# A decoder layer on one core: weight rounding on ScalarE, expert weight splits on VectorE, end sums ahead of end norms

## The edit

Loads, rounding, splits and order.

Two things move at the start: the attention weights are loaded ahead of all but the first sequence and the norm weights, each with a semaphore of its own, and three of them (wv, wg, wo) get their scaling and rounding on ScalarE and two clipping passes on VectorE in place of three passes there. A projection waits for its own weight alone. All 27 low parts of the expert weights are made on VectorE. At the end, the norms are a generator of their own (`end`), so that the sums of later groups can stand ahead of them, and half of the last scaling is on VectorE. `PLAN`, the planned times that set the order of all engines, is new throughout (not shown); in it the last router matmul stands at 480.01 in place of 493.55.

```diff
 # sync
+            load_x(0)
+            e.dma_start(norm_w[:], ...)
             e.dma_start(ident[:], ...)
             ...
-            for b in range(B):
-                e.dma_start(x[:, b * NT:(b + 1) * NT, :], ...)
-            w.wait_ge(*prep_v.at(0, "int6"))
+            for j in range(7):
+                w.wait_ge(ld_raw[j], 16)
+            load_x(1)
+            ...
+            for b in range(2, B):
+                load_x(b)
+            w.wait_ge(*prep_v.at(0, "int5"))
             for n, W in (("xWkT", xWkT), ...):
 # scalar
+                for j in (2, 4, 5):
+                    yield
+                    src = raw(order[j], w_raw)
+                    w.wait_ge(*prep_v.at(0, "scale"))
+                    e.activation(src, src, ACT.Identity, bias=round_c[:, 0:1], scale=w_scale[:, j:j + 1])
 # vector, start
-                w.wait_ge(ld_wbit, 112)
-                for j, n in enumerate(order):
-                    e.tensor_reduce(w_sums[:, j:j + 1], raw(n, w_raw), AX.X, ALU.add, apply_absolute_value=True)
+                for j in (3, 0, 1, 6, 2, 4, 5):
+                    yield
+                    w.wait_ge(ld_raw[j], 16)
+                    e.tensor_reduce(w_sums[0:src.shape[0], j:j + 1], src, AX.X, ALU.add, apply_absolute_value=True)
-                for j, n in enumerate(order + ["wgk2"]):
+                for j in (3, 0, 1, 6):
                     e.tensor_scalar(src, src, s, 1.0, ALU.mult, ALU.min)
                     e.tensor_scalar(src, src, -1.0, ROUND, ALU.max, ALU.add)
                     e.tensor_scalar(dst, src, ROUND, None, ALU.subtract)
+                for j in (2, 4, 5):
+                    w.wait_ge(*prep_a.at(0, f"rd{j}"))
+                    e.tensor_scalar(dst, src, ROUND, 1.0, ALU.subtract, ALU.min)
+                    e.tensor_scalar(dst, dst, -1.0, None, ALU.max)
 # expert weight parts
+        T_W = 437.64 + 1.0
+        STEP_W = 1.6
 # scalar
-            def weights():
+            def splits():
                 for q in range(SRC):
-                    yield
+                    yield T_W + STEP_W * q
                     w.wait_ge(ld_w[q // 3], 48)
                     if q >= 2:
-                        w.wait_ge(*(w_v if q - 2 < W_DVE else w_g).at(0, f"lo{q - 2}"))
+                        w.wait_ge(*w_v.at(0, f"lo{q - 2}"))
                     e.activation(split_of(q, HI), raw_w[q], ACT.Copy)
 # vector (gpsimd's weights() is gone)
-                for q in range(W_DVE):
-                    yield
+                for q in range(SRC):
+                    yield T_W + STEP_W * q + 1.5
                     w.wait_ge(*w_a.at(0, f"hi{q}"))
                     e.tensor_tensor(split_of(q, LO), raw_w[q], split_of(q, HI), ALU.subtract)
 # vector, end: leaves final(), which makes the sums
+            def end():
+                for g in range(TILES // GF):
                     yield T_G[g] + 2.0
                     w.wait_ge(*fin_a.at(g, "rs"))
                     newton(...)
                     e.scalar_tensor_tensor(st[:, 8:12], mv[:, :, 0], -1.0, st[:, 12:16], ALU.mult, ALU.mult)
+                    for v in range(2, GF):
+                        e.tensor_scalar(xu, xu, mv[:, v, 0:1], st[:, 12 + v:13 + v], ALU.subtract, ALU.mult)
 # scalar, end
-                    for v in range(GF):
+                    for v in range(2):
                         e.activation(xu, xu, ACT.Identity, bias=..., scale=...)
```

More of the change, by code:

```diff
@@ L113 @@
-        "cross": [[98.58, 100.35, 103.28, 105, 106.97, 108.94, 114.98, 117.37, 119.69, 123.86, 129.51, 139.28, 145.24],
[7 rows of a table removed]
[L121 to L129, removed]
[16 rows of a table removed]
+        "prep": [14.52],
@@ new lines @@
+        "context": [38.33, 43.59, 44.63, 49.06, 50.09, 52.44, 54.84, 57.15, 59.52, 60.15],
+        "turn": [[28.33, 29.31, 32.86, 33.78, 34.72],
+                 [61.11, 61.57, 62.73, 63.18, 64.13],
+                 [89.2, 89.93, 93.57, 94.61, 95.73],
+                 [137.38, 139.21, 145.84, 146.43, 147.46],
+                 [189.68, 195.51, 196.55, 197.13, 197.95],
+                 [237.99, 238.45, 241.71, 245.46, 247.44],
+                 [289.94, 295.61, 298.18, 300.37, 300.83],
+                 [334.62, 340.07, 341.11, 341.69, 348.68]],
@@ new lines @@
+        "project": [[35.64, 36.58, 37.46, 40.58, 41.44, 42.72, 43.16, 46.19, 48.11],
[7 rows of a table added]
+        "levels": [[42.13, 54.26, 56.56, 58.93, 62.14, 64.8, 69.28, 71.52, 73.3],
[7 rows of a table added]
+        "outputs": [[75.71, 76.68, 84.38, 85.3, 86.25, 87.17],
+                    [122, 123.94, 138.3, 140.13, 141, 143.26],
+                    [181.89, 182.86, 192.97, 193.67, 194.38, 195.08],
+                    [229.23, 231.17, 242.42, 243.13, 243.83, 244.53],
+                    [280.01, 281.95, 293.67, 294.37, 295.07, 296.08],
+                    [326.83, 327.8, 337.54, 338.23, 338.95, 339.64],
+                    [368.29, 370.89, 380.23, 380.92, 381.63, 382.32],
+                    [413.56, 415.49, 427.34, 427.96, 428.91, 429.5]],
@@ new lines @@
+        "cross": [[95.14, 96.46, 99.39, 101.1, 103.08, 105.18, 108.28, 110.44, 112.77, 118.24, 127.4, 130.55, 141.43],
[7 rows of a table added]
+        "router": [[151.26, 152.75],
+                   [199.52, 201.88],
+                   [246.85, 248.48],
+                   [297.6, 298.91],
+                   [342.68, 343.99],
+                   [385.09, 386.92],
+                   [432.02, 433.64],
+                   [478.28, 480.01]],
+        "warm": [45.76, 46.42, 46.64, 46.85, 47.06, 47.28, 47.49, 47.7, 51.87, 63.64, 66.4, 67.76, 69.57, 69.78, 69.99, 70.2, 70.42,
[17 rows of a table added]
@@ L190 @@
-        "outputs": [[80.76, 82.7, 83.67, 87.3, 87.99, 90.6, 91.3, 95.27, 97.44],
[7 rows of a table removed]
-        "cross": [[99.7, 115.69, 119.05, 119.54, 122.63, 123.11, 127.83, 128.32, 134.53, 135.01, 143.21, 149.37, 151.11],
[7 rows of a table removed]
-        "router": [[153.92, 157.27],
-                   [204.07, 206.22],
-                   [259.13, 261.27],
-                   [303.72, 305.87],
-                   [348.61, 350.85],
-                   [392.44, 394.59],
-                   [445.11, 447.25],
-                   [492.89, 495.11]],
@@ L214 @@
-        "weights": [449.04, 450, 454.73, 456.71, 458.67, 462.44, 465.26, 466.22, 468.15, 470.9, 471.86, 474.19, 476.41, 478.81, 480.84, 483.06, 485.28, 487.5, 489.71, 491.93, 494.15, 496.37, 498.59, 500.8, 503.02, 505.24, 507.46],
+        "prep": [9, 16.19, 17.32, 18.45],
+        "context": [38, 40.82, 47.44, 48.45, 51.29, 52.29, 54.37, 56.91, 59.44],
+        "quantise": [[6.8, 7.2, 7.93, 27.19, 28.18, 29.16, 30.15, 31.14],
[7 rows of a table added]
+        "turn": [[32.12, 32.71, 33.98, 34.9, 35.84],
+                 [61.78, 62.36, 63.39, 63.98, 64.79],
+                 [92.83, 93.42, 94.99, 96.71, 97.3],
+                 [145.11, 145.69, 146.72, 147.31, 148.24],
+                 [195.81, 196.4, 197.21, 197.8, 200.12],
+                 [240.98, 244.73, 246.7, 248.24, 248.83],
+                 [297.45, 299.11, 300.1, 301.04, 302.61],
+                 [340.37, 340.96, 344.93, 345.64, 349.34]],
@@ new lines @@
+        "project": [[39.13, 39.64, 40.14, 41.83, 42.42, 43.35, 45.27, 47.18],
[7 rows of a table added]
+        "gates": [[49.46, 52.85],
+                  [80.74, 84.94],
+                  [131.68, 141.79],
+                  [189.88, 195.27],
+                  [226.35, 232.78],
+                  [290.98, 295.93],
+                  [334.84, 339.49],
+                  [377.53, 382.17]],
+        "levels": [[70.81, 71.37, 72.65, 75.06],
+                   [110.29, 110.86, 113.11, 117.17],
+                   [174.91, 175.47, 177.73, 180.47],
+                   [220.26, 220.83, 223.08, 225.82],
+                   [267.35, 267.92, 271.26, 277],
+                   [319.85, 320.42, 322.67, 325.41],
+                   [361.31, 361.87, 364.13, 366.99],
+                   [405.24, 405.81, 408.06, 410.8]],
@@ new lines @@
+        "outputs": [[77.66, 79.44, 80.4, 83.53, 84.23, 85.51, 86.42, 90.11, 94],
[7 rows of a table added]
+        "cross": [[95.8, 110.01, 112.14, 112.62, 115.62, 116.11, 122.21, 122.7, 129.21, 129.7, 137.58, 146.38, 150.12],
[7 rows of a table added]
+        "router": [[152.09, 154.24],
+                   [200.7, 203.44],
+                   [247.74, 252.12],
+                   [298.26, 300.68],
+                   [343.34, 345.52],
+                   [386.05, 388.48],
+                   [432.98, 435.13],
+                   [479.36, 481.58]],
@@ L235 @@
-        "gates": [[55.89, 57.43],
-                  [97.57, 99.09],
-                  [154.05, 155.95],
-                  [194.29, 198.18],
-                  [228.07, 236.78],
-                  [282.69, 286.47],
-                  [327.7, 332.94],
-                  [380.88, 384.67]],
```

(197 more changed lines are left out.)

76 lines of the change are left out of this document (7 added, 69 removed), and 187 rows, old and new, of the table PLAN.

## The program it belongs to

```python
# x: (8, 256, 256) f32, ctx: (8, 77, 256)
def bitlinear(x, norm_w, w):              # weights and activations rounded
    xn = rmsnorm(x, norm_w)
    s = 127 / max|xn| per row;  xq = clip(round(xn * s), -128, 127) / s
    t = 1 / mean|w|;            wq = clip(round(w * t), -1, 1) / t
    return xq @ wq.T
# 1. gated linear attention, 4 heads, q k v g gk by bitlinear, then bitlinear(o * silu(g), wo)
x = layernorm(x + gla(x))
# 2. cross attention on ctx, 16 heads
x = layernorm(x + xattn(x, ctx))
# 3. a shared expert and 8 routed ones, top 2 of 8 for every row
h_e = silu(x @ w1[e].T) * (x @ w3[e].T);  y_e = h_e @ w2[e].T
x = layernorm(x + y_shared + sum_e combine[e] * y_e)
```

## The kernel as it stood

| | before |
|---|---|
| median of 3 runs | 807.75 us (803.22 to 809.32) |
| the profiled execution | 808.92 us, span 807.0 us |
| TensorE matmul busy | 688.9 us (85%) |
| VectorE busy | 481.3 us (60%) |
| ScalarE busy | 432.4 us (54%) |
| GpSimd busy | 271.7 us (34%) |
| mean granted TensorE clock | 0.927 |
| chain that ended last | TensorE 61%, VectorE 20%, ScalarE 11%, DMA 2% |

### Its profile

How to read it: one execution, slowest core, us unless ns; L and a number is a source line. 1 busy time by engine, 2 the same in 40 slices (tenths; PEclk the granted TensorE clock), 3 DMA queues, 4 the chain that set the end, 5 groups by cost and what they waited for, 6 DMA issues and landing times.

```text
span 807.0 us, 19913 instructions
## 1 busy us (share of the span) xinstructions
PE 688.9 (85%) x8027; PEld 464.0 (57%) x8027; DVE 481.3 (60%) x1237; ACT 432.4 (54%) x892; POOL 271.7 (34%) x243
## 2 busy tenths in 40 slices
PE   0258799898899999999888999878999999999960
PEld 0225566566566565666556654765666666667840
DVE  2974767696877868684653655583434333343766
ACT  1456777958777686856432455622444434443333
POOL 4310331213113040101005759482444444431760
PEclk9979889998899999999976979789999999999985
DMA  7079920000000000000001795010111111211342
GB/s 264 0 222 358 351 90 3 2 2 2 2 2 3 2 2 3 2 2 3 2 2 53 248 387 198 1 53 7 60 60 61 60 61 53 63 44 34 105 124 78
DMA packets 48709, 61.90 MB, mean 77 GB/s; under 512 B 5938, under 2 KB 39568, under 8 KB 48621
## 3 DMA queue, kind: packets, MB, share of 16 engines
q1 hardware_dynamic: 41756, 45.00, 16.4%
q0 software_dynamic: 4944, 13.51, 5.5%
q10 hardware_dynamic: 1920, 2.13, 0.8%
HBM read 31.53 MB, written 29.10 MB: 75 GB/s over the span
## 4 chain that ended last, share of the span: by engine, by line
PE 61%; DVE 20%; ACT 11%; issue 3%; DMA 2%; SPq 1%; ACTq 1%; DVEq 0%
PE psum L1166 13%; PE psum L1188 6%; PE psum L1023 4%; PE psum L1110 4%; PE psum L802 3%; PE psum L926 2%; PE psum L1002 2%; PE psum L1126 2%; PE psum L1176 2%; PE psum L1045 2%; PE psum L1026 2%; PE psum L989 2%; DVE late L1757 2%; PE psum L955 2%; DMA late<-in_wgk2T 1%
## 5 line engine op out<-in xcount | busy, mean ns | idle before, releaser
L1166 PE MATMUL psum<-early,late 128*128 x468 | 107.4, 379 | 0.6 <-issue 0.6
L712 POOL TENSOR_TENSOR early<-x,early 128x512 f32<-128x512 f32 x40 | 51.6, 1307 | 109.8 <-PE psum L855 103.0
L773 POOL TENSOR_TENSOR late<-late 128x512 bf16<-128x512 f32 x39 | 42.5, 1090 | 110.6 <-ACT late L1488 110.6
L721 POOL TENSOR_TENSOR early<-early 128x512 f32<-128x512 f32 x16 | 18.5, 1161 | 170.0 <-DVE early L1714 169.9
L1166 PEld LDWEIGHTS psum<-early,late 128*128 128x128 bf16 x468 | 45.8, 98 | 47.4 <-issue 1.1
L802 PE MATMUL psum<-late,ident_bf 125*128 125x512 bf16 x249 | 69.0, 398 | 1.5 <-DVE x L1739 1.5
L1975 DVE TENSOR_TENSOR late<-late,psum 128x512 f32<-128x512 f32 x39 | 26.9, 689 | 63.6 <-PE psum L1166 60.8
L1188 PE MATMUL psum<-early,late 128*128 x468 | 57.5, 273 | 0.0
L1488 ACT ACTIVATE late<-late 128x512 bf16<-128x512 f32 x39 | 24.6, 630 | 56.1 <-DVE late L1975 56.1
L1677 DVE TENSOR_TENSOR early<-early 128x512 f32<-128x512 f32 x56 | 42.0, 750 | 20.0 <-PE psum L926 15.9
L1110 PE MATMUL psum<-late,early 128*128 128x256 bf16 x384 | 48.1, 286 | 0.0
(11 more groups left out here) (286 smaller groups left out, 1574.3 us busy)
## 6 DMA issues: line engine op xcount, KB each, us to landing
x_slots<-zeros SPq DMA_DIRECT2D x1, 17280.0 KB, 53.0
y_slots<-late SPq DMA_DIRECT2D x39, 128.0 KB, 1.7
early<-in_w1T SPq DMA_DIRECT2D x8, 512.0 KB, 11.2
early<-in_w3T SPq DMA_DIRECT2D x8, 512.0 KB, 10.4
early<-in_w2T SPq DMA_DIRECT2D x8, 512.0 KB, 11.4
x<-in_x SPq DMA_DIRECT2D x8, 256.0 KB, 8.8
out<-x SPq DMA_DIRECT2D x16, 128.0 KB, 1.7
early<-in_norm_w SPq DMA_DIRECT2D x1, 640.0 KB, 7.1
```

Of the source, the lines that this page charges most:

```text
L712: e.tensor_tensor(xn[:, j].rearrange("p (i d) -> p i d", i=NT), x[:, b * NT:(b + 1) * NT, :], bcast(norm_w[:, j], NT), ALU.mult).then_inc( ...
L773: e.tensor_tensor(tl_r[k % 2], h_r[k % 2], th_r[k % 2], ALU.subtract).then_inc(*th_g.of(k, "lo"))
L1166: mm = e.matmul(bank[:], xx[:, d, :], w_part(expert + 1, half, part, d * F, F), start=pi == 0 and d == 0, stop=pi == 2 and d == DC - 1)
```

## A guess before measuring

The prediction took TensorE to bound the kernel between 560 and 760 us, unchanged, with other holders around it; minus 10 us (start), minus 3 (expert weights) and minus 10 (end) sum to minus 23: 785 us, range 773 to 798.

## On the chip

Run time went down by 3.1%.

The kernel after the change takes 780.58 us (median of 4 runs, 776.32 to 784.42) against 805.49 us before (4 runs of the same series): ratio 0.969, 95% interval 0.9612 to 0.9767, faster by 25 us. The profiled execution took 782.5 us, its span is 780.7 us, and the mean granted clock is 0.952 in place of 0.927.

The account below looks back on a forecast made before the run.

Parts of the forecast that it names:

- the 8 to 12 us that were counted: Start of the kernel: the part counted of a term of minus 10 us from loading the cross-attention constants earlier.
- Start, the mechanism: Start: cross-attention constants load only after the last attention weight is rounded; TensorE works little before them, later blocks follow.
- Start, the size of the step: Start: last rounding at 30 to 33 us in place of 42, so the constants some 10 us earlier.
- Start, what of it lasts: Start: blocks behind the constants follow their order, so minus 10 us, of which 8 to 12 are counted.
- Expert weights: Around the expert weights: without GpSimd's low parts, routed rows load 6 to 8 us earlier; after give-back, minus 3 us.
- the prediction's own worry: Last cross attention: 24 us more on VectorE, and each split stands in order behind a transfer that may land late.
- 4 of 7: Expert weights: about 4 of 7 us gained are given back to VectorE's added low parts, leaving minus 3 us.
- End: End of the kernel: last sums near 789 in place of 801.1 us, minus 11, about 1 lost to VectorE: minus 10.
- if sums keep up with the gathers: End: sums no longer held back by earlier norms follow the gathers, so the last end near 789 us.

## Looking back

### Why the time came out within the range, and which terms were off

The prediction said 785 us (773 to 798), as minus 10 us at the start, minus 3 us around the expert weights and minus 10 us at the end. Measured: 805.49 to 780.58 us, minus 25. The sum holds in part by luck: the 13 us put on the expert weights and the end came out at about 6, and the gap was filled by the start and by a new order for which the prediction had no term.

The main cause is the start. With the new start put alone into the kernel before, it took 794.67 us against 806.46 (ratio 0.989, 0.982 to 0.997), 11.8 us of the 25; with the new order of the sequences as well, 790.45 us (0.981, 0.974 to 0.988), 16.0 us. By itself the start is within the 8 to 12 us that were counted. And within the start it is the cross-attention constants: when their loads were held back to their old time, with the weights and the first projections still early, the gain was gone (806.85 us, ratio 0.997, 0.994 to 1.001). What is loaded behind the constants was held back with them.

- **Start, the mechanism: right.** The prediction put the gain on the constants, which load only when the last attention weight is rounded and which TensorE's further work stands behind. The run with the loads held back shows it.
- **Start, the size of the step: too small.** The last rounding was put at 30 to 33 us and the constants 10 us earlier; measured are 24.7 us and, at the first matmul on them, 17.7 us (57.0 to 39.3). The rounding begins 9.3 us earlier (17.3 in place of 26.6 us), because the sums are taken as the weights land and because VectorE's steps for the first sequence, 4 us that stood ahead of the rounding, now stand mostly behind it. The passes had also been slow in part because GpSimd ran beside them, some 5 us over five passes: one over 32 columns took 1.24 us there and takes 0.24 us now that GpSimd's products are done ahead of it. These are the two passes, before and after (start, length, what):

```profile
34.46 1.24 DVE L1558 TENSOR_SCALAR late<-late,w_scale 128x32 f32<-128x32 f32 x1
```

```profile
17.29 0.24 DVE L1571 TENSOR_SCALAR late<-late,w_scale 128x32 f32<-128x32 f32 x1
```

- **Start, what of it lasts: about right.** With the start alone, in the old order, the first matmul on the constants came 8.7 us earlier, since the first sequence's projections stand ahead of it, and the last norms of sequences 2 to 6 ended 11.6 to 12.0 us earlier.
- **Expert weights: the step that failed is that an earlier load of routed rows is worth 6 to 8 us, of which 4 are given back.** Counted from the end of the last cross attention the load did come 6.4 us earlier (32.1 to 25.7 us), but with 20 splits put back on GpSimd it came at 520.53 us of the span in place of 517.07 and the first routed product stood at 533.7 us, against 535.0. What splits on GpSimd cost is VectorE's small operations: in the routing, which the shared expert's chunks wait behind on VectorE, 4.10 us for one that takes 0.20 us alone; in the last norm of the last cross attention 7.7 us for four that take 0.6 us alone. Moving the splits gained 6.0 us from the last cross attention to the first routed product and lost 6.1 us in the last cross attention (54.8 us before, where the prediction reckoned with 60), in which the first high and low part stand in order behind a transfer that lands 7.9 us after its issue. That was the prediction's own worry, and it takes back all, not 4 of 7: with the splits put back the kernel took 781.09 us, 0.5 us from after. With the splits begun 7 us later in the order, the same 27 splits held the last cross attention for 55.8 us in place of 60.9, so 5 of the 6.1 us are their place. Their work on VectorE costs only the rest, because the 8 us of low parts that stand in its chain replace the 7 us that GpSimd's splits had cost its last norm (54.1 us with them put back). With that place the first routed product came 100.5 us behind the first weight load in place of 104.5, and the kernel took 778.07 us, a difference that the runs don't resolve.
- **End: mis-sized, minus 5.6 us in place of minus 10.** The step that failed is "if sums keep up with the gathers". They don't: the last gather's instruction ends at 765.40 us and the last sums at 774.98, 9.6 us later, where the prediction had some 5. The prediction's own figures, 801.1 to 789 us, give 12 us where it wrote 11. VectorE, which also serves the shared expert's chunks and now half of the last scalings, is busy 10.25 of the last 11 us of sums, so the end moved from an order that held sums back to VectorE's own work. With the end put back alone the kernel took 786.17 us, and its last sums ended at 781.19 us.

16.0, 0.5 and 5.6 us make 22.1 of the 24.9; the rest lies within the spread of the runs (776 to 784 us for the kernel after). Not shown is what the new order alone is worth: 4.2 us between two medians whose intervals overlap.

The Trainium skill (SBUF — State Buffer, section Who interferes with whom) states that VectorE and GpSimd share a pair of ports, that one- and two-input operations of VectorE of certain kinds need it, and that whoever comes first holds it for its whole instruction. The traces agree: the operations of 2 to 39 columns that took 1 to 4 us beside GpSimd's 2.1 us splits take 0.15 to 0.2 us without.

### What to carry to other kernels

At the start, look for the last link that everything else stands behind, here constants that load into the area of the weights, and hold it back alone in one run to see what hangs on it. When work moves from one engine to another in a fixed order, ask which transfer its first piece waits for and what stands behind that piece: the place cost 5 us of a stage of 60.9 here. Look, too, at what the work costs its neighbours on either engine: in that stage some 7 us beside GpSimd and 8 us on VectorE, so that, well placed, it took 55.8 us with the work moved and 54.1 without. When an order that held an engine back is undone, the next bound can be the engine's own busy time in that stretch, as it was here, so add that up before claiming the whole idle time.

### What was not expected of the hardware

**The same idle time, with and without a lower clock.** In the seventh sequence TensorE is busy 5.03 of 7 us in the kernel before and with the new start put alone into it. Behind it the granted clock is 0.57 in one and 1.00 in the other (length, busy time of TensorE, its weight loads, VectorE, ScalarE and GpSimd, then the clock, by stretch; before, then the start alone):

```profile
405.00:412.00 7.00, 5.03 (x103) 2.92 (x91) 6.89 (x16) 0.69 (x2) 0.00 (x0) 1.00 0.01 2
412.00:440.00 28.00, 27.49 (x183) 19.44 (x179) 6.11 (x16) 9.77 (x23) 8.07 (x8) 0.57 0.07 25
```

```profile
392.00:399.00 7.00, 5.03 (x95) 3.00 (x94) 6.90 (x17) 0.11 (x1) 0.00 (x0) 1.00 0.01 2
399.00:420.00 21.00, 18.39 (x219) 13.04 (x218) 6.43 (x18) 10.93 (x25) 6.57 (x7) 1.00 0.08 27
```

From the sixth sequence's last norm to the seventh's it is 58.0 us in one and 50.8 in the other, 7 us that neither the order nor the work explains. With the constants held back to their old time it is 56.6 us, and in the five other traces with the early constants 50.0 to 51.1; whether the early constants spare the kernel this or chance does is not shown. The four runs of the start alone took 789.84, 790.87, 798.47 and 798.88 us with mean granted clocks of 0.949, 0.947, 0.934 and 0.934; an event of this kind is of the size that parts the two pairs, but only the first run has a trace. Runs of the kernel before spread likewise, from 800.36 us at 0.945 to 808.24 at 0.934, so at like clocks the start alone is worth some 8 to 10 us (an estimate from these runs), a little under the 11.8 of the medians. The event is also part of why the profiled executions, 807.0 and 787.9 us of span, lie further apart than the medians.

**GpSimd twice in a row.** An operation of VectorE waited through two of GpSimd's. With 20 splits put back on GpSimd, the add of 39 columns began at 510.57 us, just behind the first of two splits (510.41), and ended at 514.67 us with the second (514.61): 4.10 us, where it takes 0.20 us alone.
